# The preparation of four images in another order, with five quarter buffers for x

## What was changed

x gets a fifth quarter buffer, in place of a separate weight buffer (wk) of the same size. An image uses four of the five; odd and even images start one apart, so that one quarter of the next image is loaded an image ahead. ScalarE now issues the loads of x, one after each gathered quarter. The tables have 16 steps per image for 12, newer images come first within a step, the logits come in four parts, product steps lie at other places (24 of 64 in the preparation), and TensorE does the pieces ahead of the products of a step. Normalising, the filter's scaling and the biases go from VectorE to ScalarE, the filling of the bands to GpSimd. The ring of bands has 3 places for 6, that of xs 4 for 3. The second shifted copy stays with VectorE (ACT_SHIFTS is 0).

```diff
-BR = 6
-XR, WR, ST = 3, 4, 3
+BR = 3
+XR, WR, ST = 4, 4, 3
 RIM_OPS = 3
...
-PERIOD, SPAN = 12, 19
+PERIOD, SPAN = 16, 26
 START = [PERIOD * _b for _b in range(IMGS)]
 READY = [_s + SPAN for _s in START]
-CONV_AT = (0, 1, 2, 4, 5, 10, 11)
+CONV_AT = (1, 11, 12, 13, 14, 15)
+LAST_CONV_AT = (16, 18, 20, 21, 23, 24, 25)
+SHIFT_FROM = START[-1] + 11
...
-        free = s >= START[-1] + PERIOD or s % PERIOD in CONV_AT
+    for s in range(READY[-1] + 1):
+        free = s - START[-1] in LAST_CONV_AT if s >= START[-1] + PERIOD else s % PERIOD in CONV_AT
...
-PE_AT = {0: ["mean"], 1: ["var"], 3: ["logits", "rims", "logit_bias"], 5: ["peer_max"],
-         10: ["taps"], 11: ["conv0"], 12: ["ln_mean"], 13: ["ln_var"], 15: ["conv1"], 16: ["bias_fold"]}
-DVE_AT = {0: ["stats1b", "group_mean"], 1: ["group_var", "group_rstd"], 2: ["means_by_tile"],
-          3: ["logit_bias", "rims"], 4: ["logit_max"], 5: ["turn0"], 6: ["turn1", "peer_max"], 7: ["turn2"], 8: ["turn3"],
-          9: ["weigh", "stats0a"], 10: ["total", "normalise", "taps", "stats0b"], 11: ["conv0", "stats1a"],
-          12: ["ln_mean"], 13: ["ln_var"], 14: ["ln_relu"], 15: ["conv1"], 16: ["bias_out"]}
-ACT_AT = {1: ["root"], 4: ["exp"], 13: ["ln_root"]}
-SP_AT = {10: ["spectral0"], 11: ["spectral1"], 16: ["band_out"], 17: ["bands_in", "spectral2"]}
-for _n in range(4):
-    PE_AT[6 + _n] = [f"eturn{_n}"] + [f"gather{_i}" for _i in range(4 * _n, 4 * _n + 4)]
-    ACT_AT[6 + _n] = [f"eturn{_n}"]
-    SP_AT.setdefault(7 + _n, [])[:0] = [f"image{_n}"]
-PE_AT[6] = ["eturn0", "eturn1"] + PE_AT[6][1:]
-PE_AT[7] = ["eturn2"] + PE_AT[7][1:]
-PE_AT[8] = ["eturn3"] + PE_AT[8][1:]
-PE_AT[9] = PE_AT[9][1:] + ["total"]
-ACT_AT[8].append("peer_exp")
-for _n in range(2):
-    SP_AT[8 + _n].append(f"weights{_n}")
+ACT_SHIFTS = 0
+PE_AT = {0: ["mean"], 1: ["var"], 2: ["logits0"], 3: ["logits1"], 4: ["logits2"], 5: ["logits3", "rims", "logit_bias"],
+         7: ["peer_max", "eturn0", "eturn1"], 8: ["gather0", "eturn2"], 9: ["gather1", "eturn3"], 10: ["gather2"],
+         11: ["gather3", "total"], 12: ["taps"], 13: ["conv0"], 17: ["ln_mean"], 19: ["ln_var"], 22: ["conv1"],
+         25: ["bias_fold"]}
+DVE_AT = {0: ["stats2", "sum_means", "group_mean"], 1: ["group_var"], 2: ["means_by_tile"], 3: ["early_stats"],
+          5: ["logit_bias", "rims"], 6: ["logit_max"], 7: ["turn0", "peer_max"], 8: ["turn1"], 9: ["turn2"],
+          10: ["turn3", "weigh"], 11: ["total", "next_stats0"], 13: ["next_stats1"], 15: ["fil_stats"],
+          18: ["ln_mean"], 19: ["ln_var"], 20: ["ln_relu"], 26: ["bias_out"]}
+ACT_AT = {1: ["root"], 6: ["exp"], 7: ["eturn0", "eturn1"], 8: ["eturn2", "peer_exp", "image0"], 9: ["eturn3", "image1"],
+          10: ["image2"], 11: ["normalise", "early_image"], 12: ["taps"], 14: ["conv0"], 19: ["ln_root"], 22: ["conv1"]}
+POOL_AT = {23: ["band_fill"]}
+SP_AT = {2: ["spectral0", "spectral1"], 24: ["band_out"], 25: ["bands_in"], 26: ["spectral2"]}
...
-        self.weights = [shared[:, 0], shared[:, 1]]
-        self.img = shared[:, 2:2 + IMGS // 2].rearrange("p b (c w) -> p b c w", w=W)
+        self.weights = [shared[:, slot] for slot in (1, 2, 4, 0, 3)]
+        self.img = [shared[:, slot].rearrange("p (c w) -> p c w", w=W) for slot in (0, 3)]
...
+def kept_slot(b):
+    return 0 if b % 2 == 0 else XSLOTS - 1
+def visits(b):
+    return list(range(1, XSLOTS - 1)) + [kept_slot(b)]
...
+        def x_loads(b, slot):
+            return b + 1 if slot in range(1, XSLOTS - 1) else b // 2 + 1
+        def load_x(eng, b, slot):
+            first = b % 2
+            eng.dma_start(xt[:, slot], x_pix[b, slot - first]).then_inc(x_in[slot], 16)
...
+                step(n, [(pieces[name], b) for b in reversed(range(IMGS)) for name in table.get(s - START[b], ())])
                 if ahead:
                     name, count, stage = ahead
                     last = next((i for i, k in enumerate(ORDER) if READY[STEPS[k][0]] > s), NSTEP) - 1
                     conv.upto(name, min(done + count, last), stage)
-                step(n, [(pieces[name], b) for b in range(IMGS) for name in table.get(s - START[b], ())])
...
+            def band_fill(b):
+                pool.wait_ge(act_conv1, T * (b + 1))
+                nc.gpsimd.tensor_tensor(fshift[:], fsum[:], means[:, b % 2], ALU.mult).then_inc(p_fshift, 1)
+                centre = filw[:, :, TAPS // 2:TAPS // 2 + 1]
+                nc.gpsimd.tensor_scalar(centre, centre, 1.0, None, ALU.add).then_inc(p_centre, 1)
...
+            def next_image(b, m):
+                act.wait_ge(pe_step["taps"], TURNS * b + CHUNK * (m + 1))
+                if b + 1 < IMGS:
+                    load_x(act, b + 1, 1 + m)
+                elif m < 2:
+                    spectral.load_weights(act, m)
+            def early_image(b):
+                if b + 2 < IMGS:
+                    act.wait_ge(pe_step["taps"], TURNS * (b + 1))
+                    load_x(act, b + 2, kept_slot(b))
+                elif b + 1 == IMGS:
+                    act.wait_ge(pe_step["taps"], TURNS * (b + 1))
+                    spectral.load_weights(act, 2)
+            def normalise(b):
+                act.wait_ge(pe_step["taps"], TURNS * (b + 1))
+                act.wait_ge(s_rsum, b + 1)
+                nc.scalar.activation(taps_n[:], taps_ps, ACT.Identity, scale=rsum[:, 0:1]).then_inc(act_norm, 1)
+            def taps(b):
+                act.wait_ge(pe_step["fold"], b + 1)
+                for t in range(T):
+                    nc.scalar.activation(fil[:, t, :], fil_ps[:, t, :], ACT.Identity, bias=shifts[:, b % 2, t:t + 1],
+                                         scale=rstds[:, b % 2, t:t + 1]).then_inc(act_fil, 1)
...
+            def stats_of(b, slot):
+                dve.wait_ge(x_in[slot], 16 * x_loads(b, slot))
+                block = x[:, slot].rearrange("p i h c n -> p (i h) c n")
+                for c in range(CG):
+                    done(v.bn_stats(stats[:, slot, c].rearrange("p e t -> p (e t)"), block[:, :, c, :]))
...
+            def conv1(b):
+                act.wait_ge(pe_step["conv1"], b + 1)
+                if b:
+                    act.wait_ge(p_bias_sel, QUADS * b)
+                for t in range(T):
+                    nc.scalar.activation(filw[:, t, :], fil_ps[:, t, :], ACT.Identity, bias=c1r[:, b % 2, t:t + 1],
+                                         scale=rstds[:, b % 2, t:t + 1], accum_out=fsum[:, t:t + 1]).then_inc(act_conv1, 1)
...
+            def sum_means(b):
+                settle()
+                v.tensor_reduce(msum[:], window(b)[:, :, :, :, 1].rearrange("p s c e -> p c s e"), AX.XY, ALU.add).then_inc(s_stat, 1)
...
+                for q in range(4):
+                    part = slice(CG // 4 * q, CG // 4 * (q + 1))
+                    v.tensor_tensor(kws[:, part], kw[:, part], rstd[:, part].unsqueeze(2).broadcast_to([P, CG // 4, TK]), ALU.mult
+                                    ).then_inc(s_kws, 1)
...
-                done(v.tensor_tensor(kwm[:], kws[:], means_cg[:].unsqueeze(2).broadcast_to([P, CG, TK]), ALU.mult))
...
+                done(v.scalar_tensor_tensor(shifts[:, b % 2], mean, -1.0, scale, ALU.mult, ALU.mult))
+                done(v.tensor_tensor(c1r[:, b % 2], c1b[:], scale, ALU.mult))
...
-            def conv1(b):
-                dve.wait_ge(pe_step["conv1"], b + 1)
-                done(v.tensor_tensor(fil[:], fil_ps, c1b[:].unsqueeze(2).broadcast_to([P, T, TAPS]), ALU.add))
...
+            def logits(b, q):
+                pe.wait_ge(s_kws, 4 * b + q + 1)
+                if b and q == 0:
                     pe.wait_ge(act_eturn, 4 * b)
-                    pe.wait_ge(s_tapsn, b)
-                for c in range(CG):
+                    pe.wait_ge(act_norm, b)
+                first = b % 2
+                for c in range(CG // 4 * q, CG // 4 * (q + 1)):
                     for a in range(4):
                         part = slice(QTR * a, QTR * (a + 1))
                         for h in range(2):
-                            ins = mm(z_ps[TK * h:TK * h + TK, a], kws[part, c, :], x[part, :, h, c, :],
-                                     start=c == 0, stop=c == CG - 1)
-                ins.then_inc(pe_step["logits"], 1)
...
+            def gather(b, r):
+                pe.wait_ge(act_eturn, 4 * b + r + 1)
+                for k in range(CHUNK):
+                    pe.wait_ge(s_turn, TURNS * b + CHUNK * r + k + 1)
+                    for h in range(2):
+                        ins = mm(taps_ps[TK * h:TK * h + TK, :], e_t[:, r % 2, P * k + TK * h:P * k + TK * (h + 1)],
+                                 x[:, visits(b)[r], k, h].rearrange("p c n -> p (c n)"),
+                                 start=r == 0 and k == 0, stop=r == 3 and k == CHUNK - 1)
+                    ins.then_inc(pe_step["taps"], 1)
...
             def step(n, work):
+                for piece, b in work:
+                    piece(b)
                 if n is not None:
                     conv.products(pe, n, 0)
```

(186 more changed lines are left out.)

168 lines of the change are left out of this document (53 added, 115 removed).

## The program it belongs to

```python
def _L0_conv_ref(x, K_w, K_b, conv0_w, conv0_b, ln_w, ln_b, conv1_w, conv1_b):   # x is _gn(x)
    key = jnp.einsum('bchw,oc->bohw', x, K_w) + K_b[None, :, None, None]
    key = key.reshape(b, kk, hw).transpose(0, 2, 1)
    key = jax.nn.softmax(key, axis=1)
    filters = jnp.einsum('bcn,bnk->bck', query, key).reshape(b, c, k, k)
    filters = jnp.einsum('bcij,oc->boij', filters, conv0_w) + conv0_b[None, :, None, None]
    filters = (filters - mean) * jax.lax.rsqrt(var + LN_EPS)      # mean, var of the whole image's filters
    filters = jax.nn.relu(filters * ln_w[None] + ln_b[None])
    filters = jnp.einsum('bcij,oc->boij', filters, conv1_w) + conv1_b[None, :, None, None]
    ...                                                            # depthwise 7x7 of x with these filters
# --- layer 0 ---
x = x + _L0_conv_ref(_gn(x), ...)
# --- layer 1: fft2, a product of channels at each frequency, ifft2 ---
x = x + _L1_conv_ref(_gn(x), weights1, weights2)
```

## Baseline

| what | value |
|---|---|
| time, median of 3 runs | 1073.66 us (1072.22 to 1078.91) |
| the profiled execution, its own time | 1074.06 us |
| its span, slowest core | 1072.3 us |
| spans of the 8 cores | 1048.7 to 1072.3 us |
| PE busy | 595.2 us (56%) |
| DVE busy | 438.1 us (41%) |
| ACT busy | 279.1 us (26%) |
| POOL busy | 253.4 us (24%) |

### One profiled run, no edit

One profiled execution on the slowest core, in us unless ns is written; L12 is line 12 of the kernel. 1 busy time (PEld: TensorE's weight loads), 2 busy tenths in 40 slices (PEclk: granted clock), 3 DMA queues, 4 the chain that ended last, 5 costly groups with the idle time before them and its releaser, 6 DMA issues. The chain is left out here.

```text
span 1072.3 us, 20643 instructions; the slowest of 8 cores (1048.7 to 1072.3 us)
## 1 busy us (share of the span) xinstructions
PE 595.2 (56%) x9058; PEld 373.5 (35%) x9058; DVE 438.1 (41%) x710; ACT 279.1 (26%) x343; POOL 253.4 (24%) x390
## 2 busy tenths in 40 slices
PE   0186577556836688371174274654456545556654
PEld 0132443324314433240163162533334333434544
DVE  3547648674748538160421422222223223322224
ACT  0010004222313212251163263232233233223100
POOL 2000003222114311351242344222222344321000
PEclk9987568856875588756578586887678686787887
DMA  9607124711393118938657356987687768776767
GB/s 276 194 1 250 64 50 130 244 49 48 70 296 98 45 54 217 132 106 131 162 161 151 109 153 182 299 271 225 191 276 253 245 221 275 242 253 230 252 113 225
DMA packets 143129, 186.17 MB, mean 174 GB/s; under 512 B 106752, under 2 KB 124928, under 8 KB 133696
## 3 DMA queue, kind: packets, MB, share of 16 engines
q1 hardware_dynamic: 138432, 117.75, 41.9%
q10 hardware_dynamic: 4608, 67.11, 18.0%
HBM read 152.32 MB, written 32.51 MB: 172 GB/s over the span
## 5 line engine op out<-in xcount | busy, mean ns | idle before, releaser
L303 DVE COPY xs<-xs 64x2504 f32<-64x2504 f32 x64 | 107.9, 1689 | 297.5 <-ACT xs L284 297.0
L284 ACT COPY xs<-xs 32x2512 f32<-32x2512 f32 x64 | 146.0, 2285 | 220.2 <-POOL xs L260 219.4
L321 PE MATMUL conv_ps<-xs,ws 128*32 128x256 f32 x2048 | 161.3, 464 | 16.9 <-DMA ident<-in_ident 13.0
L252 POOL COPY xs<-rim 32x144 f32<-32x144 f32 x64 | 26.9, 420 | 511.8 <-DMA xs<-in_x_steps 511.8
L275 POOL TENSOR_TENSOR ws<-bands,ch_mask 128x256 f32<-128x256 f32 x128 | 95.3, 761 | 103.4 <-DMA bands<-band 103.4
L321 PEld LDWEIGHTS conv_ps<-xs,ws 128*32 128x32 f32 x2048 | 69.1, 129 | 93.6 <-issue 55.1
L617 DVE BATCH_NORM_STATS2 stats<-xt 128x6 f32<-128x512 f32 x128 | 77.3, 677 | 50.7 <-DMA xt<-in_x_pix 50.3
L1420 PE MATMUL m_ps<-xt,xr 128*32 128x64 f32 x3328 | 68.7, 252 | 22.9 <-issue 22.2
L1420 PEld LDWEIGHTS m_ps<-xt,xr 128*32 128x32 f32 x3328 | 64.0, 132 | 31.6 <-issue 29.4
L704 DVE STREAM_TRANSPOSE xt<-xt 128x1024 f32<-128x1024 f32 x64 | 73.0, 1206 | 0.1
L909 PE MATMUL z_ps<-xt,e_t 128*64 128x512 f32 x256 | 67.4, 667 | 5.9 <-DVE xt L704 4.6
(11 more groups left out here) (134 smaller groups left out, 689.3 us busy)
## 6 DMA issues: line engine op xcount, KB each, us to landing
xt<-in_wts ACTq DMA_DIRECT2D x22, 2048.0 KB, 9.4
xt<-in_x_pix SPq DMA_DIRECT2D x16, 2048.0 KB, 13.7
xs<-in_x_steps SPq DMA_DIRECT2D x64, 315.0 KB, 5.4
y_rest<-stage SPq DMA_DIRECT2D x48, 256.0 KB, 5.3
wk<-in_wts ACTq DMA_DIRECT2D x6, 2048.0 KB, 10.1
bands<-band SPq DMA_DIRECT2D x128, 64.0 KB, 3.6
xt<-in_wts SPq DMA_DIRECT2D x4, 2048.0 KB, 9.8
spec<-xh SPq DMA_DIRECT2D x2, 2112.0 KB, 9.3
```

The lines of the kernel that those rows point to most:

```text
L284: self.nc.scalar.copy(self.xs[QP:2 * QP, n % XR, :, 0:ERUN - 1], self.xs[0:QP, n % XR, :, 1:ERUN]).then_inc(self.copied, 1)
L303: self.nc.vector.tensor_copy(self.xs[2 * QP:4 * QP, n % XR, :, 0:ERUN - 2], self.xs[0:2 * QP, n % XR, :, 2:ERUN]).then_inc(self.shifted, 1)
L321: ins = self.nc.tensor.matmul(self.ps[n % 2][QP * q:QP * (q + 1), part], lhs, rhs, start=s == 0, stop=s == 1)
```

## Measured

New time over old: 0.8883, so faster.

The changed kernel took 958.71 us, the median of 4 runs (948.21 to 966.05), beside 1075.07 us for the kernel before: a ratio of 0.8883 with a 95% interval of 0.8803 to 0.8963. The profiled execution took 959.77 us and has a span of 958.0 us on its slowest core. A time here is the median of all runs of a kernel, and a ratio is of its fast runs alone, without those in which one die's clock was lower; the median of the fast runs is lower by at most 6 us.

What follows compares the result with a forecast made beforehand. The prediction took TensorE to limit each preparation period at 83 us; of 83 us gross gain some 60 would remain, so 1073.7 - 60 gives about 1014 us, 80% within 980 to 1052.

Steps and rivals of the forecast that it cites:

- TensorE's order delayed the logits: Preparation: logits ready but queued behind the older image's second dense product; reordering estimated at 15 us for three images, 45 us.
- the fifth buffer: Preparation: with loads spread over the gathers, it removes most of VectorE's 24.0 us of waits for quarters of x.
- early statistics: Preparation: one quarter of the statistics on VectorE moves under the logits, 14.5 us.
- the way to a slower kernel: Preparation: five product steps together, late xs loads, VectorE held behind shifted copies, statistics stalled; about 1090 us, slower 0.07.
- 83 us gross: Preparation: sum of the logits' order, x waits and statistics terms, all on the path; some 60 net, 20 per period.
- terms of 38 us: Preparation: the x-wait term, most of 24 us, and the early statistics term, 14.5 us.
- a deduction of 23 us: Preparation: 83 us gross cut to some 60 net, because TensorE's work was said to limit each period to 83 us.
- the later stages stay as long as they are: Stages after the preparation: with one product step fewer, they should keep their length; no gain counted.

## Review

### Why the prediction was too high

The prediction was too high because it left the fourth place in the ring of xs out of its sum. In the changed kernel that place alone is worth 54 us: with three places put back it took 1013.2 us, with four 958.7. All the rest of the change gives 62 us (1013.2 beside 1075.5), where the forecast of 1014 us had 60. Counted the other way round the rings weigh more still: the kernel before with nothing but the two new rings, four places of xs and three of bands, took 982.5 us, 93 less, and the rest of the change then takes off 24 more.

- **That TensorE's order delayed the logits, put at 45 us for three images**, was right. With the logits alone put back behind the older image's dense product, the last logits came 49.8 us later and the kernel took 996.1 us.
- **That the fifth buffer would remove most of a 24 us wait for x, and early statistics another 14.5 us**, was right in the wait (24.0 to 0.4 us in the same stretch) and wrong in what the two bring. The changed kernel with the logits alone put back reached its last logits at 376.9 us, the kernel before with the new rings at 377.6: beyond the order of the logits and the rings, the new preparation gains nothing net. Neither of the two was run alone. What stands against them in the trace is VectorE's wait for ScalarE's copy ahead of the shifted copy, which rose from 13.6 to 87.9 us between 60 and 400 us; one such wait, 21.84 us, came from GpSimd standing 28.70 us for the bands. That is the mechanism which the prediction gave as the way to a slower kernel, with the bands in the place of xs.
- **That of 83 us gross some 60 would be left, 20 a period**, came out in the sum and not in its parts: the last logits came 61.5 us sooner, but the three periods became 24.6 us shorter, no shorter and 28.9 us shorter. The sum is in part luck, since terms of 38 us that brought nothing net stood beside a deduction of 23 us. The reason for the deduction, that TensorE needs 83 us a period (its own row gives 84, 60.28/80 of 111.6), does not hold: the whole periods after the change held 51.1, 73.9 and 68.7 us of TensorE work, and the first took 68.5 us. It would also have allowed some 28 us a period, not 20. In the first period TensorE's granted clock was 0.75 beside 0.64, a rival for part of the gain that no run parted.
- **That the later stages stay as long as they are** is the step that failed. The forward transform went from 132.9 to 114.8 us, the mixing from 347.2 to 309.3. The prediction had the line that gives the ring of xs a fourth place before it and priced nothing for it. With three places put back the mixing took 346.1 us and the forward transform 126.5; with four places and three of bands in the old kernel they took 308.9 and 113.0. Neither the third block of weights (the kernel took 955.9 us with it loaded late) nor the number of product steps left to the mixing (306.4 us with 28 for 27) does it.
- **How the place acts.** VectorE makes the shifted copy of the step two ahead, in order, before its own work of the mixing. With three places that step's load may start only when the step three before it is done; in the row looked at it was issued 8 us after GpSimd had begun to wait for it. VectorE waited for the load, the rims and the first copy, and in the mixing of the kernel before TensorE stood 86.6 us for the copy of yc that VectorE makes after that. In the changed kernel it stood 28.9 us, with its fourth place taken away 69.6. With three places and the copies asked for one step later it stood 2.1 us, and the mixing took 320.5 us: 25.6 of the 36.8 us that the place is worth there. The other 11.2 us stay open.
- **The two parts do not add.** Alone in the old kernel the new rings gave 93 us, the change with three places of xs 62, together 116; the shorter ring of bands is in both, and its own share is not shown. The old order with the new rings goes from the last logits to the forward transform in 125.2 us, the new one in 147.7; with one product step fewer there it is 134.6 us, and the time 937.1. Why that step costs more there than elsewhere stays open.

The Trainium skill (Trainium Kernel Development and Optimization, Best Practices) advises to double-buffer so that DMA overlaps with compute. Here three places were not enough for copies made two steps ahead: the time of the changed kernel with four was 54 us lower.

### What to carry to other kernels

How many places a ring needs is read against the look-ahead of those who use it. In this kernel a load for step n+2 in a ring of three can only start when step n-1 has ended, and an engine that asks for it before its other work passes that wait on to all of it. Where no memory is left for another place, asking one step later took back 25.6 of 36.8 us in the mixing, and the kernel as a whole was slower for it (1036.4 us beside 1013.2). In a diff with many parts, price every changed constant by the stages that use it, also those whose code is untouched: here the two ring lines alone, in the old kernel, gave 93 us where the whole change gave 116.

### What was not expected of the hardware

In the mixing the same bytes moved in less time, so DMA was busier: a share of 0.74 and 240 GB/s before, 0.88 and 264 GB/s after. Single transfers took longer, and the kernel was still faster: the median from issue to landing of a 2 MB block of weights went from 9.4 us (22 loads) to 12.4 (31 loads).

```profile
670.00:1038.00 368.00, 206.19 (x5330) 144.35 (x5327) 99.22 (x142) 108.42 (x131) 98.54 (x149) 0.78 0.74 240
```

```profile
596.00:931.00 335.00, 210.73 (x5295) 144.62 (x5296) 98.00 (x140) 104.70 (x126) 84.16 (x139) 0.79 0.88 264
```

The columns are the busy us of TensorE, its weight loads, VectorE, ScalarE and GpSimd, then the granted clock, the DMA share and GB/s. The first row is the mixing before, the second after, each with the 16 to 20 us behind its last product. TensorE's granted clock is nearly the same in both, 0.78 and 0.79, and its busy time too; the gain there is in waits.
